# Strassen right-hand sums of two sub-tiles placed later on VectorE, and the rounded half of h cut by ScalarE from the third block on

## The chip, the cores and the metric

The kernel runs on all eight NeuronCores of one Trainium2 chip. Each core takes 16 of the 128 graphs (1024 token rows of 512 values) and shares nothing with the others. The metric is the device time in microseconds of the slowest core; lower is better.

## The reference

One pre-norm transformer layer on graphs of 64 nodes, in fp32. Per core there are 8 sub-tiles of 128 tokens, two graphs each.

```
nx = layernorm(x) * ln1_g + ln1_b
q, k, v = nx @ Wq + bq, nx @ Wk + bk, nx @ Wv + bv        # 8 heads of 64
scores = where(adj, q k^T / 8, -1e9); attn = softmax(scores)
x = x + (attn @ v) @ Wo + bo
nx = layernorm(x) * ln2_g + ln2_b
x = x + gelu(nx @ W1 + b1) @ W2 + b2                       # 512 -> 2048 -> 512, exact gelu
```

## The kernel before

**Arithmetic.** Every large product is made from three TensorE passes on operands cut in two: a rounded part `hi` and a rest `lo` (hi x lo, hi x hi, lo x hi; lines 1155 to 1157). So each operand needs a `hi` copy (a cast to fp32r) and a `lo` difference (raw minus hi) before TensorE may use it.

**Tiling.** The 1024 tokens are two tiles of 512, each of four sub-tiles of 128 (sub-tiles 0 to 3 and 4 to 7). A half of the first layer's products of the MLP (7 in place of 8, after Strassen and Winograd) works on sums of quadrants of the turned and normalised activations, the *right sums* T1 to T4, and on sums of quadrants of W1, the *left sums*, which POOL forms.

**Order.** Nothing is scheduled by the machine: each of the five engines has one program written out in order, and semaphores order them against each other. The places of concern, with line numbers of the profile:

- `residual(n)` (L946, VectorE) adds the projected attention of sub-tile n from PSUM to the rows. It signals `x1_ready`. It is also what frees the PSUM bank: there are two banks `ps_unit`, used in turn by the steps of `STREAM`, and the step "hidden 7" may start only once the bank of "project 6" was read, that is after `residual(6)`.
- `row_stats`, `mean_and_variance` (L870 to L877, VectorE), `norm_power` (L465, POOL) and `normalise` (L884, VectorE) make the second layer norm. `normalise(14)` and `normalise(15)` are the second norm of sub-tiles 6 and 7. TensorE turns the result (`turn`, L1227), and ScalarE scales it (`full_zT`, L609, four instructions).
- `right_sum(m)` (L968, L969, L971, L973, VectorE) forms four sums for one sub-tile, m = 12 to 15. Each reads two tensors in SBUF.
- `lo_o(n)` (L937, VectorE, two instructions) cuts the attention output of sub-tile n. It signals `oT_ready`, for which `project_out(n)` on TensorE waits.
- `cut_h(q)` (L956, L960, VectorE) cuts block q of the hidden activations h into `h_hi` (the cast, L956) and `h_lo` (the difference, L960) and signals `h_parts_ready`, for which `down(q)` on TensorE waits. `h_hi` and `h_lo` have two buffers, q % 2, so block q may be cut only when `down(q - 2)` is done (`mlp_done`). For q from 8 on ScalarE makes `h_hi` (L688, `gelu_and_hi`), and VectorE only `h_lo`.
- `right_hi(name)` (L703, ScalarE) and `right_lo(name, k)` (L979, VectorE) cut the sums T2, T3, T4 and later T1 and B22. `p6`, `p7` and `p4` on TensorE use T2, T3 and T4.
- POOL waits, before the second group of left sums (L490), for the `lo` parts of T2 and T3 (`right_ready` at 4), and cuts weights (L471) and left sums (L513) in between.

TensorE's program in the stretch is: transposed probabilities of sub-tile 7, turn, `hidden_half(6, 0)`, `hidden_half(7, 0)`, `attend(7)`, `hidden_half(6, 1)`, `hidden_half(7, 1)`, `project_out(7)`, `turn(14)`, `down(0)`, `down(1)`, `turn(15)`, `down(2)` to `down(6)`, then p6, p7 and the rest of the MLP, interleaved. One `down` is 12 matmuls, as is one `project_out`.

Of the kernel before, what the change touches and what calls it, by code (L numbers as in the profile page):

```python
# [33 lines left out]
SL = 4  # L34
TOK = SL * P
TILES = GRAPHS * NODES // TOK
SUBS = TILES * SL
# [20 lines left out]
PAIRS = FC // 2  # L58
# [18 lines left out]
def build_program():  # L77
# [27 lines left out]
    with ctx:  # L105
# [68 lines left out]
        T2 = at("t2_raw", 28, half)  # L174
# [22 lines left out]
        def h_rows(r):  # L197

            if r < PAIRS:
                return h[:, r, :]  # L200
            if r < FC:
                return h_21[:, r % 2, :]
            c = (r - FC) // 2
            return h[:, c, :] if r % 2 == 0 else snap[:, c, :]
# [37 lines left out]
        right_sums = sem("right_sums")  # L242
# [53 lines left out]
        late_h_hi_ready = sem("late_h_hi_ready")  # L296
# [294 lines left out]
        def _(act):  # L591
            def cut_hi(k):

                (hi, _, raw), loaded = weight_chunk(k)
                act.wait_ge(loaded, 16)
                act.activation(hi, raw, ACT.Copy).then_inc(w_hi_ready, 1)  # L596
# [68 lines left out]
            def gelu(r):  # L665

                if r < PAIRS:
                    act.wait_ge(stash_out, r + 1)
                    ins = act.activation(h_rows(r), h_rows(r), ACT.Gelu)
                else:  # L670
                    if r < FC:
                        act.wait_ge(c21_ready, r - PAIRS + 1)
                    else:
                        act.wait_ge((c22_ready, c12_ready)[r % 2], (r - FC) // 2 + 1)
                    c = w2_chunk(r)
                    ins = act.activation(h_rows(r), h_rows(r), ACT.Gelu, bias=b1_col[:, c:c + 1])  # L676
                ins.then_inc(h_ready, 1)

            def gelu_and_hi(r):

                gelu(r)
                i, k = (r - 2) // FC, (r - 2) % FC
                if k == FC - 1:
                    act.wait_ge(acc_done, SL * (i + 1))
                else:
                    act.wait_ge(mlp_done, (FC - 1) * i + k + 1)
                act.wait_ge(h_ready, r + 1)
                act.activation(h_hi[:, r % 2, :], h_rows(r), ACT.Copy).then_inc(late_h_hi_ready, 1)  # L688

            def left_hi(j):  # L690

# [5 lines left out]
            def right_hi(name):  # L697

                act.wait_ge(right_sums, 4 * SL - 1 if name == "T2" else 4 * SL)
                if name == "T2":  # L700
                    act.wait_ge(unit_done, HIDDEN0 + PAIRS)
                for k in range(KC // 2):
                    act.activation(right[name][0][:, k, :], right_raw[name][:, k, :], ACT.Copy)\  # L703
                       .then_inc(right_hi_ready, 1)
# [112 lines left out]
            gelu(2)  # L817
            cut_hi(W2_CHUNK + 6)
            cut_hi(W2_CHUNK + 7)
            gelu(3)  # L820
            full_zT(SUBS + SL + 3)
            gelu(4)
            right_hi("T2")
            gelu(5)
            right_hi("T3")
            gelu(6)
            right_hi("T4")
            gelu(7)
            left_hi(1)
            cut_hi(W2_CHUNK + 8)  # L830
            cut_hi(W2_CHUNK + 9)
# [31 lines left out]
        def _(dve):  # L863
# [84 lines left out]
            def cut_h(q):  # L948

                dve.wait_ge(h_ready, q + 1)  # L950
                if q == 0:
                    dve.wait_ge(pv_done, SL)
                if q < PAIRS:
                    if q >= 2:
                        dve.wait_ge(mlp_done, q - 1)
                    dve.tensor_copy(h_hi[:, q % 2, :], h_rows(q)).then_inc(h_hi_ready, 1)  # L956
                    dve.wait_ge(h_hi_ready, q + 1)
                else:
                    dve.wait_ge(late_h_hi_ready, q - PAIRS + 1)
                dve.tensor_tensor(h_lo[:, q % 2, :], h_rows(q), h_hi[:, q % 2, :].bitcast(FP32), ALU.subtract)\  # L960
                   .then_inc(h_parts_ready, 1)

# [11 lines left out]

            def right_lo(name, k):

                dve.wait_ge(right_hi_ready, 2 * RIGHT.index(name) + k + 1)
                hi, lo = right[name]
                dve.tensor_tensor(lo[:, k, :], right_raw[name][:, k, :], hi[:, k, :].bitcast(FP32), ALU.subtract)\  # L979
                   .then_inc(right_ready, 1)  # L980
# [98 lines left out]
            for n in range(SL, SUBS - 1):  # L1079
                apply_mask(n + 1)  # L1080
                shift(n + 1)
                lo_o(n)
                if n > SL:
                    normalise(SUBS + n - 1)
                divide(n + 1)
                if n == SUBS - 2:
                    right_sum(SUBS + SL)
                residual(n)
                row_stats(SUBS + n)
                mean_and_variance(SUBS + n)  # L1090
            normalise(2 * SUBS - 2)
            lo_o(SUBS - 1)
            right_sum(SUBS + SL + 1)
            cut_h(0)
            residual(SUBS - 1)
            row_stats(2 * SUBS - 1)
# [1 line left out]
            cut_h(1)  # L1098
            normalise(2 * SUBS - 1)
            cut_h(2)  # L1100
            right_sum(SUBS + SL + 2)
            cut_h(3)
            right_sum(SUBS + SL + 3)
            cut_h(4)
            right_lo("T2", 0)
# [406 lines left out]
```

## Time and profile before

| | |
|---|---|
| median of 3 runs | 300.01 us (299.95 to 319.79) |
| profiled execution | 299.98 us, span of its slowest core (core 6) 298.3 us |
| spans of the eight cores | 293.1, 297.8, 297.8, 297.9, 298.1, 296.0, 298.3, 296.3 us |
| PE, PEld busy | 286.0 us (96%), 231.3 us (78%) |
| DVE, ACT, POOL busy | 176.7, 142.5, 157.2 us (59%, 48%, 53%) |
| PE waits in 123 to 182 us | 2.7 us for the rows of L946, 1.5 us for h_lo of L960 |

PE is TensorE's matmuls, PEld its weight loads, DVE VectorE, ACT ScalarE, POOL GpSimd. Matmuls are pipelined: their rows overlap, and from one start to the next a 128 x 512 matmul takes about 0.23 us. In a timeline each row gives start and duration in us, the instruction, and in brackets how long the engine had been idle and who released it. TensorE being busy nearly throughout, what counts is where it is idle, and which instruction ends that.

### The profile page before, as it was taken

The page shows a single profiled execution, that of the slowest core. Times are in us where ns is not written, and L with a number is a line of the kernel's source. Part 1 is how long each engine was busy: PE and PEld are TensorE (multiplying, and loading weights), DVE is VectorE, ACT ScalarE, POOL GpSimd, SP SyncE. Part 2 cuts the span into 40 slices and gives each one's busy share as a digit, 9 for nine tenths or more (in the row PEclk, how much of TensorE's full clock was granted, in tenths as well). Part 3 has the DMA queues.
Part 4 walks back from the last instruction along what each step waited for, and adds up shares of the span by engine and source line. Part 5 has one row for each costly group of instructions (what it writes and reads, how often), then busy time and mean ns, then how long its engine had stood idle before and what let it go on. Part 6 is the DMA issues. An engine that isn't in the chain of part 4 may idle for free.

```text
span 298.3 us, 5329 instructions; the slowest of 8 cores (293.1 to 298.3 us)
## 1 busy us (share of the span) xinstructions
PE 286.0 (96%) x1741; PEld 231.3 (78%) x1741; DVE 176.7 (59%) x271; ACT 142.5 (48%) x274; POOL 157.2 (53%) x128
## 2 busy tenths in 40 slices
PE   6889999999999999996989999999999999999995
PEld 5668888777877877875767888888888888888884
DVE  3758631676584657669899974575844645232233
ACT  2567379332475556567755336623435443333230
POOL 1525973890044007976740586998989996000000
PEclk9999999999999999999999999999999999999999
DMA  5998100004004000160298002131364300000003
GB/s 133 316 298 246 51 0 3 0 2 143 0 3 144 0 2 0 36 212 3 95 227 242 1 0 61 48 102 40 79 205 142 143 0 0 2 1 0 0 0 141
DMA packets 16298, 23.29 MB, mean 78 GB/s; under 512 B 1416, under 2 KB 8720, under 8 KB 16272
## 3 DMA queue, kind: packets, MB, share of 16 engines
q1 hardware_dynamic: 16256, 22.96, 25.6%
q8 instruction: 14, 0.23, 0.3%
q14 instruction: 12, 0.10, 0.1%
q10 hardware_dynamic: 16, 0.00, 0.0%
HBM read 20.86 MB, written 2.10 MB: 77 GB/s over the span
## 4 chain that ended last, share of the span: by engine, by line
PE 80%; DVE 5%; issue 5%; ACT 4%; DMA 3%; POOL 2%; SPq 0%; DVEq 0%; ACTq 0%; POOLq 0%
PE ps_unit L1155 12%; PE ps_unit L1157 11%; PE ps_unit L1156 11%; PE ps_o L1157 5%; PE ps_o L1155 5%; PE ps_o L1156 5%; PE ps_pair L1155 5%; PE ps_pair L1157 4%; PE ps_pair L1156 4%; PE ps_unit L1214 3%; PE ps_pT L1155 2%; PE ps_pT L1157 2%; PE ps_pT L1156 2%; ACT zT_full L609 2%; DMA left_raw<-W 1%
## 5 line engine op out<-in xcount | busy, mean ns | idle before, releaser
L471 POOL TENSOR_TENSOR w_lo<-w_raw,w_hi 128x512 fp32r<-128x512 f32 x24 | 33.4, 1411 | 16.9 <-ACT w_hi L596 16.9
L490 POOL TENSOR_TENSOR left_raw<-left_raw,left_raw 128x512 f32<-128x512 f32 x24 | 35.0, 1466 | 13.8 <-DVE T_lo L979 10.2
L960 DVE TENSOR_TENSOR h_lo<-h,h_hi 128x512 fp32r<-128x512 f32 x24 | 23.5, 980 | 21.5 <-ACT h_hi L688 20.6
L513 POOL TENSOR_TENSOR left_part<-left_raw,left_part 128x512 fp32r<-128x512 f32 x20 | 28.5, 1448 | 7.1 <-ACT left_part L695 7.1
L465 POOL TENSOR_TENSOR rstd<-var_eps,neg_half 128x1 f32<-128x1 f32 x16 | 9.5, 598 | 37.5 <-DVE var_eps L877 37.5
L1157 PE MATMUL ps_o<-w_hi,h_lo 128*128 128x512 f32 x64 | 24.9, 389 | 0.0
L1155 PE MATMUL ps_o<-w_lo,h_hi 128*128 128x512 f32 x64 | 24.9, 389 | 0.0
L1156 PE MATMUL ps_o<-w_hi,h_hi 128*128 128x512 f32 x64 | 24.9, 389 | 0.0
L676 ACT ACTIVATE h<-h,cols_sb 128x512 f32<-128x512 f32 x16 | 11.5, 716 | 23.6 <-DVE h L994 23.6
L688 ACT ACTIVATE h_hi<-h 128x512 fp32r<-128x512 f32 x16 | 10.1, 632 | 24.8 <-PE ps_o L1157 23.7
L695 ACT ACTIVATE left_part<-left_raw 128x512 fp32r<-128x512 f32 x20 | 11.6, 621 | 19.5 <-POOL left_raw L490 19.5
L960 DVE TENSOR_TENSOR h_lo<-snap,h_hi 128x512 fp32r<-128x512 f32 x8 | 5.9, 742 | 17.1 <-ACT h_hi L688 17.1
L609 ACT ACTIVATE yT_full<-ps_zT,cols_sb 128x128 f32<-128x128 f32 x32 | 12.0, 460 | 7.5 <-PE ps_zT L1227 7.5
L899 DVE TENSOR_TENSOR zT_lo<-zT_full,zT_hi 128x512 fp32r<-128x512 f32 x8 | 5.5, 691 | 15.8 <-ACT zT_hi L618 15.8
L1155 PE MATMUL ps_unit<-yT_lo,w_hi 128*128 128x512 f32 x28 | 11.9, 424 | 2.7 <-DVE rows L946 2.7
L1155 PE MATMUL ps_pair<-w_lo,h_hi 128*128 128x512 f32 x32 | 12.8, 399 | 1.7 <-DVE h_lo L960 1.5
L870 DVE BATCH_NORM_STATS2 stats<-rows 128x6 f32<-128x512 f32 x16 | 11.1, 692 | 5.4 <-DMA rows<-x 4.6
L1157 PEld LDWEIGHTS ps_o<-w_hi,h_lo 128*128 128x128 f32 x64 | 12.0, 188 | 2.5
L1156 PEld LDWEIGHTS ps_o<-w_hi,h_hi 128*128 128x128 f32 x64 | 12.0, 188 | 2.5
L1155 PEld LDWEIGHTS ps_o<-w_lo,h_hi 128*128 128x128 f32 x64 | 12.0, 188 | 2.5
L596 ACT ACTIVATE w_hi<-w_raw 128x512 fp32r<-128x512 f32 x24 | 13.8, 623 | 0.0
L884 DVE TENSOR_SCALAR z<-rows,moments,rstd 128x512 f32<-128x512 f32 x12 | 10.8, 901 | 4.8 <-POOL rstd L465 4.8
(186 smaller groups left out, 831.6 us busy)
## 6 DMA issues: line engine op xcount, KB each, us to landing
left_raw<-W SPq DMA_DIRECT2D x28, 256.0 KB, 4.3
w_raw<-W SPq DMA_DIRECT2D x16, 256.0 KB, 7.0
rows<-x SPq DMA_DIRECT2D x8, 256.0 KB, 8.9
w_raw<-W SPq DMA_DIRECT2D x2, 1024.0 KB, 6.3
out<-rows SPq DMA_DIRECT2D x8, 256.0 KB, 2.2
wv_raw<-Wv SPq DMA_DIRECT2D x4, 256.0 KB, 7.0
wq_raw<-Wq SPq DMA_DIRECT2D x4, 256.0 KB, 8.6
wk_raw<-Wk SPq DMA_DIRECT2D x4, 256.0 KB, 9.1
```

The source lines that it names most:

```text
L471: pool.tensor_tensor(lo, raw, hi.bitcast(FP32), ALU.subtract).then_inc(w_ready_pool, 1)
L490: pool.tensor_tensor(out[:, :, :], a[:, :, :], b[:, :, :], sign).then_inc(left_sums, 1)
L513: pool.tensor_tensor(lo[:, :, :], raw[:, :, :], hi[:, :, :].bitcast(FP32), ALU.subtract)\
L596: act.activation(hi, raw, ACT.Copy).then_inc(w_hi_ready, 1)
L609: act.activation(full[:, c, :], turned(m)[:, c, :], ACT.Identity, bias=beta_col[:, c:c + 1], scale=g_col[:, c:c + 1]).then_inc(zT_full_rea ...
L676: ins = act.activation(h_rows(r), h_rows(r), ACT.Gelu, bias=b1_col[:, c:c + 1])
L695: act.activation(hi[:, :, :], raw[:, :, :], ACT.Copy).then_inc(left_hi_ready, 1)
L870: dve.bn_stats(stats[:, m, :], rows[:, m % SUBS, :]).then_inc(stats_ready, 1)
L960: dve.tensor_tensor(h_lo[:, q % 2, :], h_rows(q), h_hi[:, q % 2, :].bitcast(FP32), ALU.subtract)\
L1155: pe.matmul(ps, lhs_hi, rhs_lo, start=start, stop=False, skip_group_check=adds_on)
L1156: pe.matmul(ps, lhs_hi, rhs_hi, start=False, stop=False, skip_group_check=adds_on)
L1157: return pe.matmul(ps, lhs_lo, rhs_hi, start=False, stop=stop, skip_group_check=adds_on)
```

## The change

Four edits. On VectorE `right_sum(12)` moves from ahead of `residual(6)` to behind the statistics of that sub-tile, ahead of `lo_o(7)`; `lo_o(7)` goes ahead of `normalise(14)`; `right_sum(13)` moves from ahead of `cut_h(0)` to behind the `h_lo` of block 2. The `h_hi` of blocks 2 to 7 is made by ScalarE (as it was from block 8 on), so six casts leave VectorE and six activations join ScalarE; two gelus are put one or two places earlier. One wait is added ahead of the `lo` part of T2, for sums that VectorE itself has made before.

```diff
--- before.py
+++ after.py
@@ -676,9 +676,8 @@
                     ins = act.activation(h_rows(r), h_rows(r), ACT.Gelu, bias=b1_col[:, c:c + 1])
                 ins.then_inc(h_ready, 1)
 
-            def gelu_and_hi(r):
-
-                gelu(r)
+            def hi_h(r):
+
                 i, k = (r - 2) // FC, (r - 2) % FC
                 if k == FC - 1:
                     act.wait_ge(acc_done, SL * (i + 1))
@@ -686,6 +685,10 @@
                     act.wait_ge(mlp_done, (FC - 1) * i + k + 1)
                 act.wait_ge(h_ready, r + 1)
                 act.activation(h_hi[:, r % 2, :], h_rows(r), ACT.Copy).then_inc(late_h_hi_ready, 1)
+
+            def gelu_and_hi(r):
+                gelu(r)
+                hi_h(r)
 
             def left_hi(j):
 
@@ -817,15 +820,21 @@
             gelu(2)
             cut_hi(W2_CHUNK + 6)
             cut_hi(W2_CHUNK + 7)
+            hi_h(2)
             gelu(3)
+            hi_h(3)
             full_zT(SUBS + SL + 3)
             gelu(4)
+            hi_h(4)
+            gelu(5)
+            gelu(6)
             right_hi("T2")
-            gelu(5)
+            hi_h(5)
             right_hi("T3")
-            gelu(6)
+            gelu(7)
+            hi_h(6)
             right_hi("T4")
-            gelu(7)
+            hi_h(7)
             left_hi(1)
             cut_hi(W2_CHUNK + 8)
             cut_hi(W2_CHUNK + 9)
@@ -950,13 +959,11 @@
                 dve.wait_ge(h_ready, q + 1)
                 if q == 0:
                     dve.wait_ge(pv_done, SL)
-                if q < PAIRS:
-                    if q >= 2:
-                        dve.wait_ge(mlp_done, q - 1)
+                if q < 2:
                     dve.tensor_copy(h_hi[:, q % 2, :], h_rows(q)).then_inc(h_hi_ready, 1)
                     dve.wait_ge(h_hi_ready, q + 1)
                 else:
-                    dve.wait_ge(late_h_hi_ready, q - PAIRS + 1)
+                    dve.wait_ge(late_h_hi_ready, q - 1)
                 dve.tensor_tensor(h_lo[:, q % 2, :], h_rows(q), h_hi[:, q % 2, :].bitcast(FP32), ALU.subtract)\
                    .then_inc(h_parts_ready, 1)
 
@@ -974,6 +981,8 @@
 
             def right_lo(name, k):
 
+                if name == "T2":
+                    dve.wait_ge(right_sums, 4 * SL)
                 dve.wait_ge(right_hi_ready, 2 * RIGHT.index(name) + k + 1)
                 hi, lo = right[name]
                 dve.tensor_tensor(lo[:, k, :], right_raw[name][:, k, :], hi[:, k, :].bitcast(FP32), ALU.subtract)\
@@ -1083,14 +1092,12 @@
                 if n > SL:
                     normalise(SUBS + n - 1)
                 divide(n + 1)
-                if n == SUBS - 2:
-                    right_sum(SUBS + SL)
                 residual(n)
                 row_stats(SUBS + n)
                 mean_and_variance(SUBS + n)
+            right_sum(SUBS + SL)
+            lo_o(SUBS - 1)
             normalise(2 * SUBS - 2)
-            lo_o(SUBS - 1)
-            right_sum(SUBS + SL + 1)
             cut_h(0)
             residual(SUBS - 1)
             row_stats(2 * SUBS - 1)
@@ -1098,8 +1105,9 @@
             cut_h(1)
             normalise(2 * SUBS - 1)
             cut_h(2)
+            right_sum(SUBS + SL + 1)
+            cut_h(3)
             right_sum(SUBS + SL + 2)
-            cut_h(3)
             right_sum(SUBS + SL + 3)
             cut_h(4)
             right_lo("T2", 0)
```

VectorE, from the weights of the softmax of sub-tile 7 (L931, in the changed file L940) on, before:

```order
L931 TENSOR_TENSOR probs<-probs,rowrec 128x512
L968 TENSOR_TENSOR yT_full<-yT_full 128x2x128
L969 TENSOR_TENSOR yT_full<-yT_full 128x2x128
L971 TENSOR_TENSOR t_raw<-yT_full 128x2x128
L973 TENSOR_TENSOR yT_full<-yT_full,t_raw 128x2x128
L946 TENSOR_TENSOR rows<-ps_unit,rows 128x512
L870 BN_STATS stats<-rows 128x6
L875 BN_AGGR moments<-stats 128x2
L877 TENSOR_SCALAR var_eps<-moments 128x1
L884 TENSOR_SCALAR z<-rows,moments,rstd 128x512
L937 TENSOR_TENSOR oT_lo<-ps_o,oT_hi 128x4x64 x2
L968 TENSOR_TENSOR yT_full<-yT_full 128x2x128
```

The last row opens `right_sum(13)`, behind which `cut_h(0)` stands. The same place now (`probs` is the softmax, `rows<-ps_unit,rows` the residual):

```order
L940 TENSOR_TENSOR probs<-probs,rowrec 128x512
L955 TENSOR_TENSOR rows<-ps_unit,rows 128x512
L879 BN_STATS stats<-rows 128x6
L884 BN_AGGR moments<-stats 128x2
L886 TENSOR_SCALAR var_eps<-moments 128x1
L975 TENSOR_TENSOR yT_full<-yT_full 128x2x128
L976 TENSOR_TENSOR yT_full<-yT_full 128x2x128
L978 TENSOR_TENSOR t_raw<-yT_full 128x2x128
L980 TENSOR_TENSOR yT_full<-yT_full,t_raw 128x2x128
L946 TENSOR_TENSOR oT_lo<-ps_o,oT_hi 128x4x64 x2
L893 TENSOR_SCALAR z<-rows,moments,rstd 128x512
L963 CAST h_hi<-h 128x512
```

The residual has nothing between it and the softmax; four sums now stand ahead of the cut of the attention output, and none ahead of the first cast of h.

ScalarE, from the cut of the weights 6 and 7 of W2 on, now (before, the rows of L687 were not there and the gelus, L669, stood one by one):

```order
L596 ACTIVATE w_7_hi<-w_7_raw 128x512 [waits w2_loaded7]
L687 ACTIVATE h_hi<-h 128x512 [waits mlp_done,h_ready]
L669 ACTIVATE h<-h 128x512 [waits stash_out]
L687 ACTIVATE h_hi<-h 128x512 [waits mlp_done,h_ready]
L609 ACTIVATE yT_full<-ps_zT,cols_sb 128x128 [waits zT_done]
L609 ACTIVATE yT_full<-ps_zT,cols_sb 128x128 x3
L669 ACTIVATE h<-h 128x512 [waits stash_out]
L687 ACTIVATE h_hi<-h 128x512 [waits mlp_done,h_ready]
L669 ACTIVATE h<-h 128x512 [waits stash_out] x2
L706 ACTIVATE T_hi<-t_raw 128x512 [waits right_sums,unit_done]
L706 ACTIVATE T_hi<-t_raw 128x512
```

Waits for TensorE's `down` (`mlp_done`) now stand in ScalarE's queue ahead of `full_zT(15)` and ahead of the `hi` parts of T2, T3 and T4.

## Rows read from the trace of the kernel before

**Rows 1.** The page's busy line: us, share of span, instructions.
```profile
PE 286.0 (96%) x1741; PEld 231.3 (78%) x1741; DVE 176.7 (59%) x271; ACT 142.5 (48%) x274; POOL 157.2 (53%) x128
```

**Rows 2.** Span and granted TensorE clock of three of the cores.
```profile
core 0: 293.1 us, clock 0.999
...
core 4: 298.1 us, clock 0.994
...
core 6: 298.3 us, clock 0.999
```

**Rows 3.** PE timeline, core 6: start, duration, instruction, [idle before <-releaser].
```profile
139.01 0.39 PE L1157 MATMUL ps_unit<-yT_hi,w_lo 128*128 128x512 f32 x1
142.07 0.47 PE L1155 MATMUL ps_unit<-yT_lo,w_hi 128*128 128x512 f32 x1 [2.67 <-DVE rows L946]
...
143.62 0.69 PE L1267 MATMUL ps_o<-probsT,v 64*64 64x64 f32 x32
...
147.11 0.39 PE L1155 MATMUL ps_unit<-wo_lo,oT_hi 128*128 128x512 f32 x1
...
149.83 0.60 PE L1227 MATMUL ps_zT<-ident,z 128*128 128x128 f32 x4
151.71 0.47 PE L1155 MATMUL ps_pair<-w_lo,h_hi 128*128 128x512 f32 x1 [1.28 <-DVE h_lo L960]
...
154.84 0.47 PE L1155 MATMUL ps_pair<-w_lo,h_hi 128*128 128x512 f32 x1 [0.16 <-issue]
...
158.50 0.47 PE L1155 MATMUL ps_pair<-w_lo,h_hi 128*128 128x512 f32 x1 [0.21 <-DVE h_lo L960]
```

**Rows 4.** DVE timeline, core 6, the stretch of the moved sums.
```profile
136.44 1.52 DVE L968 TENSOR_TENSOR yT_full<-yT_full 128x256 f32<-128x256 f32 x1
...
140.90 0.43 DVE L973 TENSOR_TENSOR yT_full<-yT_full,t_raw 128x256 f32<-128x256 f32 x1
141.24 0.68 DVE L946 TENSOR_TENSOR rows<-ps_unit,rows 128x512 f32<-128x512 f32 x1
...
143.11 0.15 DVE L877 TENSOR_SCALAR var_eps<-moments 128x1 f32<-128x1 f32 x1
144.07 1.43 DVE L884 TENSOR_SCALAR z<-rows,moments,rstd 128x512 f32<-128x512 f32 x1 [0.80 <-POOL rstd L465]
145.42 0.74 DVE L937 TENSOR_TENSOR oT_lo<-ps_o,oT_hi 128x256 fp32r<-128x256 f32 x2
...
150.24 0.42 DVE L956 CAST h_hi<-h 128x512 fp32r<-128x512 f32 x1
150.77 0.69 DVE L960 TENSOR_TENSOR h_lo<-h,h_hi 128x512 fp32r<-128x512 f32 x1
```

**Rows 5.** POOL timeline, core 6.
```profile
135.88 4.64 POOL L513 TENSOR_TENSOR left_part<-left_raw,left_part 128x512 fp32r<-128x512 f32 x3 [1.70 <-ACT left_part L695]
143.41 0.55 POOL L465 TENSOR_TENSOR rstd<-var_eps,neg_half 128x1 f32<-128x1 f32 x1 [2.90 <-DVE var_eps L877]
143.93 5.59 POOL L471 TENSOR_TENSOR w_lo<-w_raw,w_hi 128x512 fp32r<-128x512 f32 x4
...
167.33 4.69 POOL L490 TENSOR_TENSOR left_raw<-left_raw,left_raw 128x512 f32<-128x512 f32 x3 [10.17 <-DVE T_lo L979]
```

**Rows 6.** ACT timeline, core 6: the hi part of sub-tile 7's attention.
```profile
144.45 0.66 ACT L648 ACTIVATE oT_hi<-ps_o 128x256 fp32r<-128x256 f32 x2
```

**Rows 7.** PE timeline of core 4, the row of the residual's wait.
```profile
141.82 0.47 PE L1155 MATMUL ps_unit<-yT_lo,w_hi 128*128 128x512 f32 x1 [1.74 <-DVE rows L946]
```

**Rows 8.** DVE timeline, core 6: cast and h_lo while POOL works.
```profile
155.93 1.52 DVE L956 CAST h_hi<-h 128x512 fp32r<-128x512 f32 x1
...
167.57 1.60 DVE L960 TENSOR_TENSOR h_lo<-h,h_hi 128x512 fp32r<-128x512 f32 x1
```

**Rows 9.** ACT timeline, core 6: ScalarE's hi part of a later block of h.
```profile
180.99 0.63 ACT L688 ACTIVATE h_hi<-h 128x512 fp32r<-128x512 f32 x1
```

**Rows 10.** Waits of the whole span: total us, times, longest.
```profile
DVE h_lo L960 <- ACT h_hi L688: 37.7, 18, 3.3
```

## The prediction, as it was made before the result was known

> **What bounds the kernel now.** The page's busy line comes first: PE works 96% of the span [rows 1], and the other engines little more than half of it. A change that only moves work on VectorE and ScalarE can therefore gain only what TensorE idles, and what it can gain here lies in the stretch in which the moved instructions stand. The spans of the cores [rows 2] say whose trace counts: core 6 is the slowest with 298.3 us, core 4 is 0.2 us behind it, and both are judged below. The profiled execution took 299.98 us, 1.7 us more than its span; the median is 300.01 us, so the sum may be made against 300.0.
>
> Then the timeline of PE [rows 3], for the brackets. There are four: 2.67 us until the residual (L946) was done, 1.28 us until the first h_lo, 0.16 us and 0.21 us ahead of the next blocks. After 158.50 us TensorE waits for nobody until the end, so a microsecond won before that point reaches the end, if the other engines stay ahead. The prize is 2.67 + 1.28 = 3.95 us.
>
> Why the residual was late is in the timeline of DVE [rows 4]. Its input was there when PE had ended the projection, by about 137.2 us. VectorE had taken up a right sum at 136.44 and left it at 140.90 + 0.43 = 141.33; the residual ran at 141.24 and PE resumed 0.15 us behind its end. The four sums took 4.9 us, three of them near 1.5 us and one 0.43, on equal shapes. What differs is POOL: it was at work from 135.88 to 140.52 [rows 5], in instructions of 4.64 / 3 = 1.55 us, and the sums of 1.5 us all lie inside; the fourth, after it, takes 0.43 us. So a sum costs 0.43 us while POOL rests and 1.5 us while it works. The second right sum, at 146.09, is slowed the same way by the four weight cuts of POOL [rows 5], and holds the cast of block 0 until 150.24 [rows 4]. That is the 1.28 us.
>
> **The residual, moved ahead of the sums.** It can start when PE's projection is done, near 137.3, and ends by 138.0. PE wants the bank at 139.01 + 0.23 = 139.24 [rows 3], so the wait of 2.67 us goes, and the slower ramp behind a wait goes too: from the resumption to the attention took 143.62 - 142.07 = 1.55 us, and unbroken it is 6 x 0.23 = 1.4. The attention starts at 140.7, 2.9 us earlier, and the projection of sub-tile 7 could start at 147.11 - 2.9 = 144.2.
>
> **What is late next: the moved sum ahead of lo_o(7).** Residual to the end of the variance took 143.26 - 141.24 = 2.0 us [rows 4], so it is now done at 139.35. Then come the four sums. The price of these is the unknown of the case, since it depends on how they fall against POOL. POOL ends its third left part at 140.52, makes the power of 0.55 us [rows 5], and cuts four weights in 5.6 us, until about 146.7. From below: the first sum waits until 140.5, the others run free, 2.7 us. From above: all four at 1.5 us, 6.0 us. I take 4.9 us, what the same four cost before in the same company, three slow and one fast: 139.35 + 4.9 = 144.3. lo_o takes 0.74 us from PSUM [rows 4]; its other input is ready long before, as the hi part, 144.45 + 0.66 [rows 6], also comes 2.9 us earlier. PE gets it 0.25 us behind its end, as with h_lo (151.46 to 151.71): 144.3 + 0.7 + 0.25 = 145.2. So 1.0 us of the 2.9 is given back at the projection, which starts 1.9 us earlier than before.
>
> **Block 0.** The projection lasts 149.83 - 147.11 = 2.72 us and the turn 0.45 before other work; PE would reach down(0) at 145.2 + 2.7 + 0.5 = 148.4, the ramp included 148.5. Will block 0 be cut? After lo_o, at 145.0, stand normalise(14), 1.43 us under POOL [rows 4], the cast, and h_lo of 0.69 us. The power for that norm is long done, as the variance is 3.9 us earlier. POOL ends near 146.7, so the cast ends by 147.1 even if it has to wait, and h_lo at 147.8. The gelu of block 0 follows ScalarE's work, which moves forward 2.3 us or more with PE, and is ready by 146. Block 0 is in time: down(0) at 148.5 in place of 151.71, **3.2 us earlier**.
>
> **Block 1.** The residual of sub-tile 7 waits for the projection's end, 147.9 + 0.2. In the trace from residual to h_lo of block 1 it was 3.2 us, so it is cut at 151.3 to 151.5, and PE wants it at 148.5 + 2.75 = 151.25. A wait of 0.3 us in place of the old 0.16: **0.15 us back**.
>
> **Blocks 2 to 7, hi by ScalarE.** Six casts leave VectorE, 6 x 0.42 us [rows 4] at rest and up to 1.52 under POOL [rows 8]; six of 0.63 us [rows 9] join ScalarE, 3.8 us. ScalarE's work there (five gelus, four scalings, six hi parts of T) leaves room. Each hi part can start only when down(q - 2) is done, one block of 2.72 us before it is wanted. Chain: 0.63 + 0.69 + three hand-overs near 0.2 us = 1.9 us, 0.8 to spare. Blocks 2 to 5 also fall where POOL waits for T3 (10.17 us idle [rows 5]). The tight one is block 4, behind two right sums, 2 x 1.55 us at rest: I find it cut at 160.6 with PE there at 160.65, a wait of 0.2 us. The old 0.21 us ahead of down(2) goes in return. Net nothing, cover 0 to 0.5 us. T2, T3 and T4 come up to 3 us sooner than before for p6, p7 and p4, which have some 7 us of slack; the added wait for VectorE's own sums costs at most 0.1 us there. POOL's second left sums start about 3.5 us earlier with T3, so that engine keeps its lead.
>
> A rule of the Trainium skill speaks against this edit, and does not enter the sum. In *VectorE: DVE Perf Modes*, section Mode 2x_2P, a copy with one source in SBUF runs at double rate even in fp32, since both read ports serve one tensor; by it the cast belongs on VectorE. The rows agree where POOL rests, 0.42 against 0.63 us, and not where POOL works, 1.52 us. If only the rule counted, the edit would lose 0.21 us a block, 1.3 us if all six lay on the path.
>
> **Sum.** 3.2 - 0.15 = 3.05 us: 300.0 - 3.0 = **297.0 us**. On core 4 the wait for the residual is 1.74 us [rows 7], less than core 6's. But PE there comes later to everything by some 0.6 us, while VectorE's chain through the sums to lo_o is the same; it ends about 3.0 us earlier too. Core 0, at 293.1 us [rows 2], does not set the time.
>
> **Bounds.** Sums at 2.7 us: nothing is given back at the projection, 3.95 us gained, 296.0. Sums at 6.0 us: 1.1 us less gained, 298.1. With 0.5 us for the blocks either way the forecast's own range is 295.6 to 298.4.
>
> **Rivals.**
> 1. *POOL leaves VectorE alone*, or the slowest core is another: the whole prize and a little more, 295.0 to 295.6. For it: one sum in four was fast. Against: POOL has queued work without a gap. 0.07.
> 2. *The wait moves.* The sums are slow, normalise(14) and the cast also catch a weight cut each (1.43 and 1.52 us), and block 0 is late again. Of 3.95 us only 1 to 1.6 remain: 298.4 to 299.0. For it: every two-input or normalising instruction there can be held. Against: POOL runs out of cuts near 146.7. 0.12.
> 3. *ScalarE's queue holds h*, slower than before. A hi part waits for down(q - 2) in order, and behind it wait the scaling of sub-tile 7, the gelus and the hi parts of T; if h_lo then meets POOL it takes 1.60 us [rows 8] and the chain is 2.8 us against 2.72. It decides from 3.05 / 6 = 0.5 us lost a block; at 0.6 us for six blocks the time is 300.6. Against: from block 8 on the same chain runs, VectorE waits 18 times for ScalarE's hi part [rows 10], and PE not once. 0.04.
> 4. *The cast's place decides* (by that rule): 0.21 us for each of six blocks shows at TensorE, 297.0 + 1.3 = 298.3. Against: 0.8 us of spare in the chain. 0.05.
> 5. *The change does nothing*: another wait, such as that for the probabilities of sub-tile 7, takes over the residual's. 299.5 to 300.3. 0.04.
>
> The forecast keeps 0.68. The range takes in its own, rival 4 and part of 1 and 2: 295.3 to 298.6. A difference of 2% (6 us) is what such a comparison calls a change; no case reaches below 294.0 or above 306.0, so the middle gets 0.96, and 0.02 remains on either side for what is not seen.
>
> **What would show it.** PE's wait for L946 at 142 is gone, and a new one of 0 to 2 us, for oT_lo, stands ahead of the projection of sub-tile 7; the moved sums show one to four durations near 1.5 us. The first down starts near 148.5. The casts are six fewer. PE waits before the blocks 1 and 4 are under 0.5 us. Wrong would make it a wait at down(2) to down(7) summing to over 1 us, or one that appears after 172 us, where there is none now.

## The result

| | us |
|---|---|
| before, median of 3 of the 4 runs | 299.95 (299.79 to 300.01) |
| changed, median of 4 runs | 296.75 (296.02 to 297.80) |
| ratio of the changed kernel to the one before | 0.9892, 95% interval 0.9854 to 0.9931 |
| changed, profiled execution | 297.39; spans 292.1, 293.5, 295.1, 295.8, 295.2, 292.8, 293.8, 292.7 |

Executions in which a whole die was disturbed, as in the fourth run before (319.79 us), are left out of every median and ratio from here on, which leaves one execution each for e7 and e8. 3.2 us are won, 1.1%. A second measurement of the same kernel on another occasion (below, e9) gave 296.36 us and a ratio of 0.9874 (0.9860 to 0.9888), 3.8 us.

The page's busy line of the changed kernel, against [rows 1]:

```profile
PE 284.4 (96%) x1741; PEld 230.1 (78%) x1741; DVE 169.4 (57%) x265; ACT 146.1 (49%) x280; POOL 157.1 (53%) x128
```

VectorE has six instructions less, ScalarE six more, as the edit says. Core 6 lends itself to a comparison, since it came to the transposed probabilities of sub-tile 7 at 136.99 us before and at 137.03 us now. Its PE timeline (start, duration, instruction, and in brackets the idle time and who ended it), against [rows 3]:

```profile
137.03 0.60 PE L1259 MATMUL ps_pT<-ident,probs 128*128 128x128 f32 x4
...
140.72 0.69 PE L1275 MATMUL ps_o<-probsT,v 64*64 64x64 f32 x32
144.21 0.39 PE L1163 MATMUL ps_unit<-wo_lo,oT_hi 128*128 128x512 f32 x1
...
146.93 0.60 PE L1235 MATMUL ps_zT<-ident,z 128*128 128x128 f32 x4
...
150.73 0.47 PE L1163 MATMUL ps_pair<-w_lo,h_hi 128*128 128x512 f32 x1 [0.24 <-DVE h_lo L967]
```

The attention starts 2.9 us earlier than in [rows 3], the projection 2.9 us, the turn behind it 2.9 us, and only one wait is left, 0.24 us ahead of down(1). The first down starts at 147.52 in place of 151.71, and the span is 293.8 in place of 298.3 us. VectorE and POOL on the same core, against [rows 4, 5]:

```profile
137.36 0.69 DVE L955 TENSOR_TENSOR rows<-ps_unit,rows 128x512 f32<-128x512 f32 x1 [1.03 <-PE ps_unit L1165]
...
139.35 0.92 DVE L975 TENSOR_TENSOR yT_full<-yT_full 128x256 f32<-128x256 f32 x1
140.19 0.41 DVE L976 TENSOR_TENSOR yT_full<-yT_full 128x256 f32<-128x256 f32 x1
140.53 0.41 DVE L978 TENSOR_TENSOR t_raw<-yT_full 128x256 f32<-128x256 f32 x1
141.04 1.32 DVE L980 TENSOR_TENSOR yT_full<-yT_full,t_raw 128x256 f32<-128x256 f32 x1
142.28 0.74 DVE L946 TENSOR_TENSOR oT_lo<-ps_o,oT_hi 128x256 fp32r<-128x256 f32 x2
142.95 0.85 DVE L893 TENSOR_SCALAR z<-rows,moments,rstd 128x512 f32<-128x512 f32 x1
145.94 0.54 DVE L963 CAST h_hi<-h 128x512 fp32r<-128x512 f32 x1 [2.14 <-ACT h L669]
```

```profile
135.91 4.07 POOL L513 TENSOR_TENSOR left_part<-left_raw,left_part 128x512 fp32r<-128x512 f32 x3 [1.93 <-ACT left_part L698]
139.94 0.74 POOL L465 TENSOR_TENSOR rstd<-var_eps,neg_half 128x1 f32<-128x1 f32 x1
140.65 5.54 POOL L471 TENSOR_TENSOR w_lo<-w_raw,w_hi 128x512 fp32r<-128x512 f32 x4
```

The residual now waits 1.03 us for TensorE, where TensorE had waited 2.67 us for it. The four moved sums end at 142.36, 3.0 us behind their start: one is held for 0.92 us until the last left part is over, two run in 0.41 us, the first of them inside POOL's power and the second begun inside it, and one takes 1.32 us beside the first weight cut. On the other cores the four took 2.7 to 3.0 us. lo_o follows, and nothing behind it is late.

**Two stretches for every kernel.** Since each core comes to the place at its own time, the kernels below are compared by two distances between starts of TensorE's instructions: A from the transposed probabilities of sub-tile 7 to the first down, B from there to the first product of p6. In all of them what follows, from p6 to the end of the span, is 125.8 to 126.1 us, so what a core wins in A and B reaches its end. A and B are those of one execution of each kernel, and the time goes by the slowest core, so the two need not move together.

| kernel | A: median of the cores (range), us | B, us | time of the kernel |
|---|---|---|---|
| before | 13.9 (11.4 to 14.7) | 20.6 | 299.95 |
| the whole change | 10.4 (10.4 to 10.5) | 20.5 | 296.75 |
| e1, first sums moved alone | 11.6 (11.6 to 12.1) | 20.5 | 297.35 |
| e2, second sums moved alone | 12.6 (11.2 to 14.0) | 22.1 | 300.92 |
| e3, hi parts by ScalarE alone | 13.8 (12.4 to 15.2) | 20.1 | 299.61 |
| e4, both moves, no hi parts | 10.4 (10.4 to 10.5) | 22.2 | 297.85 |
| e12, second sums and hi parts | 12.6 (11.1 to 14.5) | 20.3 | 299.93 |

### The profile page after: what moved, and what is told of

It is laid out like the page before. It is cut to its first block, busy times and chain, and to the rows that moved or that the text cites. A ratio compares the mean times of both kernels' runs of the same rounds, so it can differ in the third digit from the quotient of the medians.

```text
span 295.8 us, 5337 instructions; the slowest of 8 cores (292.1 to 295.8 us)
## 1 busy us (share of the span) xinstructions
PE 284.4 (96%) x1741; PEld 230.1 (78%) x1741; DVE 169.4 (57%) x265; ACT 146.1 (49%) x280; POOL 157.1 (53%) x128
## 4 chain that ended last, share of the span: by engine, by line
PE 80%; ACT 5%; DMA 5%; DVE 4%; issue 3%; POOL 2%; SPq 1%; DVEq 0%; ACTq 0%; POOLq 0%
PE ps_unit L1163 12%; PE ps_unit L1165 11%; PE ps_unit L1164 11%; PE ps_o L1165 5%; PE ps_o L1163 5%; PE ps_o L1164 5%; PE ps_pair L1163 4%; PE ps_pair L1165 4%; PE ps_pair L1164 4%; PE ps_unit L1222 3%; DMA wv_raw<-Wv 3%; PE ps_pT L1165 2%; PE ps_pT L1163 2%; PE ps_pT L1164 2%; ACT zT_full L609 2%
## 5 line engine op out<-in xcount | busy, mean ns | idle before, releaser
L513 POOL TENSOR_TENSOR left_part<-left_raw,left_part 128x512 fp32r<-128x512 f32 x20 | 27.7, 1411 | 7.2 <-ACT left_part L698 7.2
L687 ACT ACTIVATE h_hi<-h 128x512 fp32r<-128x512 f32 x22 | 13.9, 633 | 29.2 <-PE ps_o L1165 28.1
L465 POOL TENSOR_TENSOR rstd<-var_eps,neg_half 128x1 f32<-128x1 f32 x16 | 9.7, 610 | 34.1 <-DVE var_eps L886 34.1
L698 ACT ACTIVATE left_part<-left_raw 128x512 fp32r<-128x512 f32 x20 | 11.6, 622 | 16.2 <-POOL left_raw L490 16.2
L908 DVE TENSOR_TENSOR zT_lo<-zT_full,zT_hi 128x512 fp32r<-128x512 f32 x8 | 6.2, 773 | 17.2 <-ACT zT_hi L618 17.2
L879 DVE BATCH_NORM_STATS2 stats<-rows 128x6 f32<-128x512 f32 x16 | 11.1, 692 | 5.0 <-DMA rows<-x 4.1
L596 ACT ACTIVATE w_hi<-w_raw 128x512 fp32r<-128x512 f32 x24 | 13.8, 623 | 0.0
L1163 PE MATMUL ps_unit<-zT_lo,wk_hi 128*128 128x512 f32 x32 | 13.2, 413 | 0.0
L1163 PE MATMUL ps_unit<-zT_lo,wq_hi 128*128 128x512 f32 x32 | 12.8, 399 | 0.2 <-ACT v L626 0.2
## 6 DMA issues: line engine op xcount, KB each, us to landing
wk_raw<-Wk SPq DMA_DIRECT2D x4, 256.0 KB, 10.4
```

Source lines behind the costliest of these rows:

```text
L513: pool.tensor_tensor(lo[:, :, :], raw[:, :, :], hi[:, :, :].bitcast(FP32), ALU.subtract)\
L698: act.activation(hi[:, :, :], raw[:, :, :], ACT.Copy).then_inc(left_hi_ready, 1)
L1163: pe.matmul(ps, lhs_hi, rhs_lo, start=start, stop=False, skip_group_check=adds_on)
```

## The experiments

**e1: only the first sums moved.**

```diff
-                if n == SUBS - 2:
-                    right_sum(SUBS + SL)
                 residual(n)
...
-            normalise(2 * SUBS - 2)
+            right_sum(SUBS + SL)
             lo_o(SUBS - 1)
+            normalise(2 * SUBS - 2)
             right_sum(SUBS + SL + 1)
             cut_h(0)
```

> Only the first move: the four right sums of sub-tile 12 behind the statistics of the residual, lo_o ahead of the norm; the second group of sums stays ahead of the first cast, hi parts of h stay on VectorE. Theory (the two waits are separate, each caused by a group of sums in VectorE's queue): TensorE's wait for the residual (1.7 us on most cores, 2.7 on the slowest) is gone; the wait for the first h_lo stays near 1.3 us. From the transposed probabilities of sub-tile 7 to the first down 11.5 to 12.3 us (13.9 before, 10.4 with the whole change); time 297.7 to 298.5. Rival (one chain, the wait only moves): the first h_lo is late by all that was won, the stretch stays near 13.5 us and the time at 299.5 or more.

Measured: 297.35 us, ratio 0.9907 (0.9884 to 0.9931). The wait for the residual is gone on all eight cores; 1.10 us ahead of the first down remain on six of them, 1.4 and 1.6 on the two others. The slowest core, core 6, in its PE timeline:

```profile
149.13 0.47 PE L1154 MATMUL ps_pair<-w_lo,h_hi 128*128 128x512 f32 x1 [1.10 <-DVE h_lo L960]
```

A is 11.6 us, as the theory had it, and the time lies just under its range. The two waits are separate, and this move alone brings 2.3 us on a typical core.

**e2: only the second sums moved,** with the added wait ahead of the `lo` part of T2 (not shown).

```diff
-            right_sum(SUBS + SL + 1)
             cut_h(0)
...
             cut_h(2)
-            right_sum(SUBS + SL + 2)
+            right_sum(SUBS + SL + 1)
             cut_h(3)
+            right_sum(SUBS + SL + 2)
             right_sum(SUBS + SL + 3)
             cut_h(4)
```

> Only the second move: the sums of sub-tile 13 behind the cut of block 2. Theory: the residual's wait stays at 1.7 to 2.7 us, the wait of 1.3 us for the first h_lo goes; stretch 12.5 to 12.8 us, time 298.5 to 299.0. Rival (one chain): the first h_lo is late for another reason, such as the gelu of block 0, and nothing is won: 300.0.

Measured: 300.92 us, ratio 1.0029 (1.0005 to 1.0052): slower, if by little, and 1.9 us above the theory's range. A fell to 12.6 us as forecast, but B rose from 20.6 to 22.1, which neither theory nor rival had. The PE timeline of core 6, with its waits behind 148 us:

```profile
149.38 0.47 PE L1157 MATMUL ps_pair<-w_lo,h_hi 128*128 128x512 f32 x1 [0.15 <-issue]
156.08 0.47 PE L1157 MATMUL ps_pair<-w_lo,h_hi 128*128 128x512 f32 x1 [0.23 <-DVE h_lo L960]
162.95 0.47 PE L1157 MATMUL ps_pair<-w_lo,h_hi 128*128 128x512 f32 x1 [1.14 <-DVE h_lo L960]
```

A wait of 1.14 us is new; it is down(4), whose block now stands three groups of right sums behind block 2 in VectorE's queue, where there were two before. On a typical core A and B together are 34.7 us, 0.2 more than before; where the rest of the 0.9 us by the ratio comes from stays open.

**e3: only the hi parts.** `cut_h`, `hi_h` and ScalarE's order as in the changed kernel, the sums where they stood.

> Only the hi parts of blocks 2 to 7 on ScalarE, sums where they stood. Theory (0.8 us to spare in every block's chain): no wait longer than 0.3 us at a down, stretch 13.9 us, time 299.8 to 300.3. Rival (the cast costs 0.21 us more a block on ScalarE, on the path): 1.3 us more from the first down to p6 and 301.3. Rival (the casts held the sums): 0.5 us or more won.

Measured: 299.61 us, ratio 0.9983 (0.9967 to 0.9999), 0.2 us under the theory's range. B is 20.1 us, 0.5 less than before, the size of the second rival; no down behind the second waits. Neither a loss of 0.2 us a block nor, at a glance, much of a reason for the edit.

**e4: both moves, hi parts left on VectorE.**

> Both moves of the sums, the hi parts of h left on VectorE. Theory: as the whole change, stretch 10.4 us, from the first down to p6 20.5 us, time 296.5 to 297.2. Rival (the hi parts on ScalarE are what keeps the blocks fed behind the moved sums): waits of TensorE before blocks 3 to 5 of 0.5 us or more in all, 297.5 or more.

Measured: 297.85 us, ratio 0.9926 (0.9905 to 0.9948), 1.1 us above the whole change and 1.5 us above its second measurement. The rival was right. A is the 10.4 us of the whole change, B is 22.2. Core 5, PE timeline with its waits, and the piece of VectorE's that precedes the last:

```profile
151.31 0.47 PE L1156 MATMUL ps_pair<-w_lo,h_hi 128*128 128x512 f32 x1 [0.31 <-DVE h_lo L960]
154.97 0.47 PE L1156 MATMUL ps_pair<-w_lo,h_hi 128*128 128x512 f32 x1 [0.22 <-DVE h_lo L960]
161.84 0.47 PE L1156 MATMUL ps_pair<-w_lo,h_hi 128*128 128x512 f32 x1 [1.09 <-DVE h_lo L960]
```

```profile
152.40 1.52 DVE L956 CAST h_hi<-h 128x512 fp32r<-128x512 f32 x1
154.03 0.69 DVE L960 TENSOR_TENSOR h_lo<-h,h_hi 128x512 fp32r<-128x512 f32 x1
...
156.17 0.42 DVE L956 CAST h_hi<-h 128x512 fp32r<-128x512 f32 x1
156.70 0.69 DVE L960 TENSOR_TENSOR h_lo<-h,h_hi 128x512 fp32r<-128x512 f32 x1
...
160.37 0.42 DVE L956 CAST h_hi<-h 128x512 fp32r<-128x512 f32 x1
160.90 0.69 DVE L960 TENSOR_TENSOR h_lo<-h,h_hi 128x512 fp32r<-128x512 f32 x1
```

VectorE has no idle time between these rows. Its queue from block 2 to block 4, three casts and twelve sums long, is the limit, and the casts in it cost 0.42 + 0.42 + 1.52 us, the last figure being block 2's under POOL's weight cut. In the changed kernel (core 3, the slowest) the same piece reads:

```profile
153.81 1.78 DVE L967 TENSOR_TENSOR h_lo<-h,h_hi 128x512 fp32r<-128x512 f32 x1
...
157.04 0.68 DVE L967 TENSOR_TENSOR h_lo<-h,h_hi 128x512 fp32r<-128x512 f32 x1
...
160.72 0.68 DVE L967 TENSOR_TENSOR h_lo<-h,h_hi 128x512 fp32r<-128x512 f32 x1
```

Against this core's first down, at 149.40, block 4 is cut 12.0 us later (161.40); in e4, where it was at 148.00, 13.6 us later (161.59). Those 1.6 us are nearly all of B's difference of 1.7. They are less than the three casts, because the h_lo of block 2 now meets POOL's weight cut in the cast's place: 1.78 us for 0.69.

**e12: second move and hi parts, first sums where they stood** and the norm ahead of lo_o, as before.

> The sums of sub-tile 13 behind block 2 and the hi parts of blocks 2 to 7 on ScalarE, but the sums of sub-tile 12 where they stood, ahead of the residual. Theory (the second move costs 1.5 us behind the first down only because the casts follow it in VectorE's queue, and the hi parts on ScalarE take just that back, whatever happens at the residual): the wait of 1.7 to 2.7 us for the residual stays, 12.4 to 13.5 us to the first down, and 20.5 us from there to p6 in place of 22.1; time 298.4 to 299.2. Rival (the blocks were fed in the changed kernel because everything on VectorE was earlier): 21.5 us or more from the first down to p6 and 299.5 or more.

Measured: 299.93 us, ratio 0.9983 (0.9952 to 1.0014). B is 20.2 to 20.6 us on all cores, against e2's 22.0 to 22.3, so the hi parts on ScalarE take the loss back whatever happens at the residual: that is the theory's mechanism. The time missed its range by 0.7 us and lies where the rival had it; A ran from 11.1 to 14.5 us over the cores, and the slowest core, core 2, had the 14.5. Two things made it. The residual still meets POOL, and TensorE waited 2.43 us for it. Then the granted clock fell. Core 3 waited as long, 2.44 us, kept its clock, and has an A of 13.3 us. The two cores in the window 144 to 148 us (granted clock behind the last bracket), core 2 first, and two of core 2's PE rows there:

```profile
144.00:148.00 4.00, 4.00 (x42) 3.28 (x35) 2.17 (x3) 2.71 (x6) 4.00 (x4) 0.65 0.40 131
144.00:148.00 4.00, 4.00 (x20) 3.29 (x19) 1.31 (x4) 3.97 (x7) 3.96 (x4) 1.00 0.54 181
```

```profile
145.77 0.63 PE L1166 MATMUL ps_unit<-yT_hi,w_lo 128*128 128x512 f32 x1
146.20 0.63 PE L1164 MATMUL ps_unit<-yT_lo,w_hi 128*128 128x512 f32 x1
```

Those matmuls start 0.43 us apart in place of 0.23: TensorE ran at the lower of its two levels, 1.2 GHz, and not at 2.4 GHz.

One combination was not run: the first move with the hi parts, without the second move. From the A of e1 and the B of e3 it would be an estimate of 11.6 + 20.1 = 31.7 us, against 30.9 for the whole change.

**e5: is it POOL that makes the sums slow?** The kernel before, and on POOL one wait:

```diff
+            pool.wait_ge(x1_ready, SUBS - 1)
             left_lo(0)
```

> The kernel before, with one wait on POOL: the three left parts (L513) start only when the residual of sub-tile 6 is done. Theory (the sums of sub-tile 12 take 1.5 us in place of 0.43 because POOL works beside them): the four sums take 1.6 to 1.8 us in place of 4.9, and TensorE's wait for the residual is gone on all cores. POOL's later cuts then lie over the sums of sub-tile 13, so the wait for the first h_lo grows from 1.3 to 2.5 us or more, and the time is 298.5 to 300.0. Rival (the 1.5 us are the instruction's own, or come from its operands): the sums stay near 4.9 us and the wait for the residual at 1.7 to 2.7 us.

Measured: 300.87 us, ratio 1.0030 (1.0010 to 1.0050). Core 2 (the slowest), DVE timeline, to be read against [rows 4], and its POOL and PE rows:

```profile
136.83 0.42 DVE L969 TENSOR_TENSOR yT_full<-yT_full 128x256 f32<-128x256 f32 x1
137.16 0.42 DVE L970 TENSOR_TENSOR yT_full<-yT_full 128x256 f32<-128x256 f32 x1
137.50 0.42 DVE L972 TENSOR_TENSOR t_raw<-yT_full 128x256 f32<-128x256 f32 x1
138.02 0.43 DVE L974 TENSOR_TENSOR yT_full<-yT_full,t_raw 128x256 f32<-128x256 f32 x1
138.36 0.68 DVE L947 TENSOR_TENSOR rows<-ps_unit,rows 128x512 f32<-128x512 f32 x1
```

```profile
139.25 3.78 POOL L513 TENSOR_TENSOR left_part<-left_raw,left_part 128x512 fp32r<-128x512 f32 x3 [4.69 <-DVE rows L947]
```

```profile
145.99 0.47 PE L1156 MATMUL ps_unit<-wo_lo,oT_hi 128*128 128x512 f32 x1 [1.44 <-DVE oT_lo L938]
151.27 0.60 PE L1156 MATMUL ps_pair<-w_lo,h_hi 128*128 128x512 f32 x1 [1.83 <-DVE h_lo L961]
```

The sums took 1.6 us in place of 4.9, the residual was in time on every core, and POOL's own three instructions took 3.78 us in place of 4.64. So the slow sums are a meeting of the two engines. It brought nothing: POOL's power for sub-tile 6 and its weight cuts then came later, and 0.6 to 1.4 us of waiting for oT_lo and 1.8 us for the first h_lo took the place. The expectation had named only the second of these, and the time came 0.9 us above it.

On four of the cores, 0, 1, 2 and 4, B was 22.3 to 22.4 us too. They are the four on which the granted clock fell behind the wait for the first h_lo (0.60 to 0.93 in 148 to 152 us; 1.00 on the others), so that the matmuls of down(0) started 0.43 us apart. After that, the cast and the h_lo of a late block, which now came just behind the start of POOL's second left sums, took 1.50 and 1.59 us (core 1), and TensorE waited 0.8 to 0.9 us for that block; on core 3, with the clock kept, the cast came just ahead of POOL and took 0.43 us.

On this meeting the Trainium skill, in *SBUF — State Buffer*, section Who interferes with whom, says that a VectorE instruction with two inputs in SBUF and a GpSimd instruction that reads SBUF exclude each other, the later one waiting for the whole of the earlier. The trace agrees: 0.42 us free, 1.5 us beside POOL's instructions of 1.3 to 1.6 us, and lo_o, one of whose inputs is in PSUM, takes 0.74 to 0.76 us either way. Beside POOL's power (L465), which also reads SBUF, it does not: there a sum took its free 0.41 us, and the measurement decides.

**e6: the norm ahead of lo_o again**, in the changed kernel.

```diff
-            lo_o(SUBS - 1)
             normalise(2 * SUBS - 2)
+            lo_o(SUBS - 1)
```

> The changed kernel with the norm of sub-tile 6 ahead of lo_o of sub-tile 7 again, as it was before. Theory (behind the moved sums VectorE has 0.5 us to spare ahead of lo_o, since the hi part from ScalarE comes later): the norm of 0.55 us fits in unless it meets a weight cut of POOL; TensorE waits 0 to 1.4 us ahead of the projection of sub-tile 7, and the stretch from the transposed probabilities to the first down is 10.4 to 11.6 us. Rival (lo_o is far from any limit): 10.4 us on every core.

Measured, one execution: 296.36 us, A 10.4 to 11.1 us. On five cores TensorE waits 0.34 to 0.51 us ahead of the projection (in core 3's PE timeline):

```profile
143.81 0.47 PE L1163 MATMUL ps_unit<-wo_lo,oT_hi 128*128 128x512 f32 x1 [0.42 <-DVE oT_lo L946]
```

The expectation holds. A and B together are 30.9 to 31.7 us over the cores, against 30.9 to 31.0 in the changed kernel, so the exchange of lo_o and the norm is worth up to 0.8 us on a core, and it is not visible in the time of one execution.

**e7 and e8: how much is spare in a block.** One or two copies more on ScalarE ahead of each hi part of blocks 2 to 7, in the changed kernel (shortened: the wait that keeps the copies in order is left out):

```diff
                 act.wait_ge(h_ready, r + 1)
+                act.activation(bo_row[:, :], h_rows(r), ACT.Copy)    # one or two of these
                 act.activation(h_hi[:, r % 2, :], h_rows(r), ACT.Copy).then_inc(late_h_hi_ready, 1)
```

> The changed kernel with one copy of 0.63 us more on ScalarE ahead of each of the hi parts of blocks 2 to 7, written where nobody reads it. Theory (0.8 us to spare in each block's chain from down(q - 2) over the hi part and h_lo to down(q)): waits of TensorE before down(2) to down(6) grow by 0.5 us at most in all. Rival (no spare): 0.6 us a block, 3 us in all.

Measured, one execution: 297.64 us, B 21.2 us (20.5 without). That is 0.7 us over five blocks, a little more than the 0.5 allowed and far from 3.

> The same with two copies more, 1.26 us a block. Theory: the chain is 1.9 + 1.3 = 3.2 us against 2.72, 0.4 to 0.5 us late in each of blocks 2 to 6, 2.0 to 2.7 us more from the first down to p6 (20.5 us without). Rival (the chain is shorter than reckoned, or the copies run while ScalarE would idle anyway): under 1 us more.

Measured, one execution: 299.92 us, B 23.4 us, 2.9 us more, a little above the theory's 2.7. Core 7's waits in its PE timeline:

```profile
162.20 0.47 PE L1171 MATMUL ps_pair<-w_lo,h_hi 128*128 128x512 f32 x1 [0.95 <-DVE h_lo L975]
166.06 0.47 PE L1171 MATMUL ps_pair<-w_lo,h_hi 128*128 128x512 f32 x1 [0.85 <-DVE h_lo L975]
169.39 0.47 PE L1171 MATMUL ps_pair<-w_lo,h_hi 128*128 128x512 f32 x1 [0.34 <-DVE h_lo L975]
```

The chain over ScalarE has spare time of about one instruction of 0.63 us and not of two; the 0.8 us reckoned for a block was slightly too much: B grew by 0.13 us a block with one copy and by 0.57 with two, which leaves 0.5 to 0.7.

**e9, e10, e11: can the rest be had?** e9 is the changed kernel again. e10 moves the cut of block 1 ahead of the residual of sub-tile 7, and e11 also holds POOL's left parts until the softmax of sub-tile 7 is done:

```diff
+            cut_h(1)
             residual(SUBS - 1)
             row_stats(2 * SUBS - 1)
             mean_and_variance(2 * SUBS - 1)
-            cut_h(1)
...
+            pool.wait_ge(probs_ready, SUBS)      # e11 only
             left_lo(0)
```

> The changed kernel once more, unchanged, on the chip and beside the runs of the two that follow: 296.0 to 297.8 us, stretch from the transposed probabilities of sub-tile 7 to the first down 10.4 to 10.5 us on all cores, 20.5 us from there to p6.

> The changed kernel with the cut of block 1 ahead of the residual of sub-tile 7. Theory (TensorE's last wait, 0.2 to 0.4 us before down(1), comes from the residual and the statistics, 2.0 us, that stand ahead of the cut in VectorE's queue): the wait is gone, 20.1 us from the first down to p6, time 0.4 us lower. Rival (the gelu of block 1 is what is late, or the norm of sub-tile 7 then holds its turn): the wait stays or moves to down(2).

> As the one before, and POOL's three left parts start only when the softmax of sub-tile 7 is done. Theory (the 0.8 us that TensorE waits on some cores for the transposed probabilities comes from L940 meeting POOL, 1.5 us in place of 0.7): no core waits there, its three instructions then lie over the right sums of sub-tile 12 as before; up to 0.8 us off the slowest core, 295.8 us or so. Rival (the sums of sub-tile 12 meet POOL more often and the wait comes back ahead of the projection): no gain, stretch 10.4 to 11.5 us.

Measured: 296.36, 296.59 and 296.80 us; ratios 0.9874 (0.9860 to 0.9888), 0.9883 (0.9864 to 0.9902), 0.9897 (0.9881 to 0.9912). In e9 A was 10.4 to 10.7 us and B 20.3 to 20.5, together 30.9 to 31.1; the forecast of 10.4 to 10.5 on all cores was a little too narrow. Neither edit helps. In e10 the wait of down(1) is gone and another has come, at down(2) (core 5, PE row, and the DVE rows ahead of it):

```profile
155.05 0.47 PE L1163 MATMUL ps_pair<-w_lo,h_hi 128*128 128x512 f32 x1 [0.88 <-DVE h_lo L967]
```

```profile
151.67 1.44 DVE L893 TENSOR_SCALAR z<-rows,moments,rstd 128x512 f32<-128x512 f32 x1 [0.80 <-POOL rstd L465]
153.03 1.76 DVE L967 TENSOR_TENSOR h_lo<-h,h_hi 128x512 fp32r<-128x512 f32 x1
```

The cut of block 1 no longer fills the time in which VectorE waits for POOL's power (the 0.80 us in the bracket), so the norm of sub-tile 7 and the h_lo of block 2 come some 0.7 us later; both meet POOL's weight cuts (here 151.53 to 154.24), as they do in the changed kernel. B is 21.1 us, 0.6 more than without. The rival was right. In e11 the wait for the transposed probabilities is down to 0.2 to 0.3 us on the two cores that have one, but on four cores 0.3 to 0.8 us appear ahead of the first down, and A is 10.4 to 11.4 us. The rival had that size, but it expected the wait ahead of the projection. No kernel that was run was faster than the changed one.

## Why the prediction was right or wrong

**The residual: right.** Forecast: the attention 2.9 us earlier, no wait for the bank. Measured on core 6: 143.62 to 140.72, 2.9 us, and no wait on any core.

**What is late next: mis-sized.** The term was 4.9 us for the four moved sums, and 1.0 us given back ahead of the projection, with a new wait of 0 to 2 us for oT_lo. They took 3.0 us on core 6 and 2.7 to 3.0 on all, near the lower bound of 2.7, no wait for oT_lo appeared on any core, and nothing was given back: the projection starts 2.9 us earlier, not 1.9. The 4.9 us came from a place where VectorE met three left parts in a row; at the new place one of these was left, then the power, beside which the sums ran freely, then one weight cut. The order of POOL's instructions stood in the prediction, but the company was priced whole instead of instruction by instruction.

**Block 0: in time**, as said. The cast had even to wait 2.14 us for the gelu. The first down started 4.2 us earlier on core 6, where 3.2 were forecast; the difference is the term above.

**Block 1:** forecast a wait of 0.3 us; measured 0.2 to 0.4.

**Blocks 2 to 7: right in the sum, wrong as an account of the edit.** "Net nothing" holds between the kernel before and the changed one (B 20.6 and 20.5). In detail, the wait of 0.2 us forecast ahead of block 4 did not come, and the h_lo of block 2, counted as free of POOL, met a weight cut (1.77 us at 151.83 on core 6) and was in time all the same. But the prediction priced the hi parts as if they stood for themselves. Alone they give 0.5 us (e3); and without them the second move costs 1.5 to 1.7 us behind the first down (e2, e4), more than its 1.2 to 1.3 us ahead of it. The prediction named block 4 as the tight one, with PE and the cut 0.05 us apart; it did not say what the same reckoning gives with the casts left in VectorE's queue. Rival 3's mechanism, blocks cut later than TensorE comes for them, is real. It is VectorE's queue that brings it about, not ScalarE's, and the edit is what prevents it. Rival 4, the cast's 0.21 us more on ScalarE, decided nothing: B did not rise.

**The total.** On a typical core A and B together gave 3.6 us, on core 6 4.4, on core 0 (11.4 us before, no wait for the residual) 1.0. The prediction made its sum on core 6, found 3.05 and gave the same 3.0 for core 4, which gained 3.6. Its ceiling of 3.95 us, the two longest waits alone, was passed on core 6: the two short waits of [rows 3] and the slower ramps behind the waits belonged to the prize too. The time fell by 3.2 in one measurement and 3.8 in the other. That the first measurement lies so near 297.0 is partly luck, as two things cancel: the sums were cheaper than forecast, and the slowest core of the changed kernel's profiled execution was another one, core 3, that was late before the change begins. It came to the transposed probabilities of sub-tile 7 at 138.96 us, no core of the kernel before later than 137.63. The first rows of its PE waits in 0 to 30 us, and its stretch by windows (us; busy time and instructions of PE, PEld, DVE, ACT, POOL; granted clock, DMA share, GB/s):

```profile
PE ps_unit L1222 <- ACT zT_hi L618: 2.5, 1, 2.5
...
0.00:30.00 30.00, 23.32 (x107) 18.80 (x108) 16.91 (x34) 15.69 (x34) 11.15 (x18) 0.94 0.88 246
```

A wait of 2.5 us, and a granted clock of 0.94, in a part of the program that the change does not touch; the same core before had 0.5 us and 1.00 there. With e9, in which no core was later than 137.38 us, the gain is 3.8 us. What makes a core late in its first 30 us from run to run was not looked into; that the spread of the four runs (296.02 to 297.80) comes from there fits the spans but was not shown run by run.

## What to carry to other kernels

Price an instruction that is moved beside a rival for memory by the single instructions that it will meet, not by what it cost at its old place. An edit that looks neutral may be what makes its neighbour pay: where several edits come together, reckon the queue once without each of them. A queue with a wait in order is best fed so that what TensorE needs next stands first; here that made the stretch take 10.4 to 10.5 us on every core, where it had been 11.4 to 14.7.

## What the runs showed of the hardware

POOL's power on 128 x 1 elements (L465) took 0.54 to 0.74 us. One sum of VectorE ran at its free 0.41 us wholly while it was at work (from 140.19, against 139.94 to 140.68 on core 6), and so it was on all eight cores, unlike beside POOL's 128 x 512 instructions. A VectorE instruction that meets one of those takes between 0.6 and 1.8 us according to how much of it is left, so one measured duration of such a meeting is no price. The cost is on both sides: POOL's three left parts took 3.78 us with VectorE out of the way and 4.64 us with it [rows 5].

The granted clock of TensorE can fall behind a wait, and the wait then costs more than its own length. In the kept traces it fell between 140 and 156 us on one core of e2 (0.57 in 144 to 148 us), two of e3, one of e12 (0.65) and four of e5 (0.60 to 0.93 in 148 to 152 us), each time just behind a wait of 1.8 to 2.6 us, with matmuls 0.43 us apart in place of 0.23 for some 3 us. Other cores waited as long and kept 1.00: core 3 of e12, and core 6 of the kernel before with its 2.67 us. In the changed kernel, and in e1, e4 and e6 to e11, where no wait in this stretch is longer than 1.6 us, it fell on no core here. What decides between the two stays open, and so does how much of the gain in time over many executions comes from it.
